# A second attention layer with its source score inside a product, its division on GpSimd and its relu on VectorE

## What was changed

The source weights become column 128 of the Wh weights, so each of the four Wh products gives 129 columns and the four products with `src_w` are gone; Wh now fills two PSUM banks. ScalarE copies Wh with its source column to SBUF, and then adds that column to the destination scores in four passes, from PSUM to `t_s` in SBUF; VectorE adds the mask there. GpSimd multiplies P by the reciprocal sums before the transpose of P, which moves from frame lag 3 to 4. ScalarE's four relu passes are gone; VectorE takes relu and the sum with x in one pass from PSUM, in a single bank. The copy of x by DMA ahead of the node sums is gone, and TensorE reads x itself. `BEHIND` goes from 5 to 6, the last lag of TensorE from 8 to 10, and all frames of the layer are written out rather than looped.

```diff
-            mark(v.tensor_copy(m.wc[:, :], bank(5, D)))
+            mark(v.tensor_copy(m.wc[:, 0:D], bank(5, D)))
...
-            mark(v.tensor_copy(m.src_w[:, :], bank(2, D)))
+            mark(v.tensor_copy(m.wc[:, D:D + 1], bank(2, D)[:, 0:1]))
...
-BEHIND = 5
+BEHIND = 6
...
-        T_B, PT_B, WH_B, S_B, MEAN_B, O_B = 0, 1, 2, 3, 5, 6
+        T_B, PT_B, WH_B, S_B, MEAN_B, O_B = 0, 1, 2, 4, 6, 7
+        MEAN, O = bk[:, MEAN_B, 0:GRAPHS], bk[:, O_B, :]
+        wh_src = bk[:, WH_B:WH_B + 2, 0:2 * (D + 1)].rearrange("p b (j n) -> p b j n", j=2)
+        p_norm = m.h_s
         block = ctx.enter_context(nc.Block())
...
-                if f.live(0):
-                    s, k = f.group(), f.slot(0, 4)
-                    if f.past(0, 4):
-                        sp.wait_ge(s_read, GRP * (s - 3))
-                    sp.dma_start(m.mask[:, k, :], grp(m.MASK, s)).then_inc(mask_in[k], 16)
-                if f.live(8):
-                    s, k = f.group(8), f.slot(8, 4)
-                    sp.wait_ge(x_done, s + 1)
-                    hold(sp, m)
-                    if f.past(8, 4):
-                        sp.wait_ge(mean_done, s - 3)
-                    sp.dma_start(m.x_copy[:, k, :], grp(m.X, s)).then_inc(x_copied[k], 16)
-
-            run_frames(sp, step, 8, 4)
+                s, k = f.group(), f.slot(0, 4)
+                if f.past(0, 4):
+                    sp.wait_ge(s_read, GRP * (s - 3))
+                sp.dma_start(m.mask[:, k, :], grp(m.MASK, s)).then_inc(mask_in[k], 16)
+
+            run_straight(step, 0)
...
+                if f.live(4):
+                    s, q = f.group(4), f.slot(4, 2)
+                    pool.wait_ge(rden_done, s + 1)
+                    if f.past(4, 2):
+                        pool.wait_ge(pt_done, s - 1)
+                    for j in range(GRP):
+                        c = slice(j * D, (j + 1) * D)
+                        i = pool.tensor_scalar(p_norm[:, q, c], m.p_s[:, q, c], m.rden[:, q, j:j + 1],
+                                               m.nought[:, :], ALU.mult, ALU.add)
+                    i.then_inc(pn_ready, 1)
+
+            run_straight(step, 4)
...
+                if f.live(4):
+                    s, q = f.group(4), f.slot(4, 2)
+                    pe.wait_ge(pn_ready, s + 1)
+                    if f.past(4, 1):
                         pe.wait_ge(pT_copied, s)
-                    transpose_graphs(pe, bk[:, PT_B, :], m.p_s[:, q, :], m.ident, pt_done)
+                    transpose_graphs(pe, bk[:, PT_B, :], p_norm[:, q, :], m.ident, pt_done)
                 if f.live(1):
                     s, q = f.group(1), f.slot(1, 2)
                     pe.wait_ge(zT_copied, s + 1)
                     if f.past(1, 2):
-                        pe.wait_ge(s_read, GRP * (s - 1))
-                    pe.matmul(bk[:, S_B + q, :], m.dst_w[:, :], m.zT[:, q, :], start=True, stop=False)
-                    for j in range(GRP):
-                        c = slice(j * D, (j + 1) * D)
-                        i = pe.matmul(bk[:, S_B + q, c], m.zT[:, q, c], m.src_w[:, :], start=False, stop=j == GRP - 1)
-                    i.then_inc(s_done, 1)
+                        pe.wait_ge(t_ready, s - 1)
+                    pe.matmul(bk[:, S_B + q, :], m.dst_w[:, :], m.zT[:, q, :], start=True, stop=True).then_inc(s_done, 1)
                     if f.past(1, 1):
                         pe.wait_ge(wh_copied, s)
                     for j in range(GRP):
-                        c = slice(j * D, (j + 1) * D)
-                        i = pe.matmul(bk[:, WH_B, c], m.zT[:, q, c], m.wc[:, :], start=True, stop=True)
+                        i = pe.matmul(wh_src[:, j // 2, j % 2, :], m.zT[:, q, j * D:(j + 1) * D], m.wc[:, :],
+                                      start=True, stop=True)
                     i.then_inc(wh_done, 1)
...
                     pe.wait_ge(pT_copied, s + 1)
-                    if f.past(3, 2):
-                        pe.wait_ge(h_done, s - 1)
+                    if f.past(4, 1):
+                        pe.wait_ge(x_done, s)
                     for j in range(GRP):
                         c = slice(j * D, (j + 1) * D)
-                        i = pe.matmul(bk[:, O_B + q, c], m.pT[:, q, c], m.xv[:, k, j, D:2 * D],
-                                      start=True, stop=True)
+                        i = pe.matmul(O[:, c], m.pT[:, q, c], m.xv[:, k, j, D:2 * D], start=True, stop=True)
...
-                if f.live(8):
-                    s, k = f.group(8), f.slot(8, 4)
-                    pe.wait_ge(x_copied[k], 16 * (f.it - 1))
-                    p = f.pair(8 + f.k % 2)
+                if f.live(10):
+                    s = f.group(10)
+                    p = f.pair(10 + f.k % 2)
                     pe.wait_ge(rstd_done, (p + BEHIND + 1) * Rstd.STEPS)
+                    pe.wait_ge(x_done, s + 1)
                     for j in range(GRP):
-                        i = pe.matmul(bk[:, MEAN_B, bass.ds(s * GRP + j, 1)], m.x_copy[:, k, j * D:(j + 1) * D],
+                        i = pe.matmul(MEAN[:, bass.ds(s * GRP + j, 1)], m.X[:, bass.ds(s * W + j * D, D)],
                                       before_and_after(both.rstd, p, 1, GRP * (f.k % 2) + j, 1), start=True, stop=True)
                     i.then_inc(mean_done, 1)
 
-            run_frames(pe, step, 8, 1)
...
-                    act.wait_ge(o_done, s + 1)
-                    act.wait_ge(rden_done, s + 1)
+                    act.wait_ge(pt_done, s + 1)
                     if f.past(4, 2):
-                        act.wait_ge(x_done, s - 1)
-                    for j in range(GRP):
-                        c = slice(j * D, (j + 1) * D)
-                        i = act.activation(m.h_s[:, q, c], bk[:, O_B + q, c], ACT.Relu,
-                                           scale=m.rden[:, q, j:j + 1])
-                    i.then_inc(h_done, 1)
-                if f.live(3):
-                    s, q = f.group(3), f.slot(3, 2)
-                    act.wait_ge(pt_done, s + 1)
-                    if f.past(3, 2):
                         act.wait_ge(o_done, s - 1)
                     act.copy(m.pT[:, q, :], bk[:, PT_B, :]).then_inc(pT_copied, 1)
-                if f.live(2):
-                    s, q = f.group(2), f.slot(2, 2)
-                    act.wait_ge(l_ready, s + 1)
-                    if f.past(2, 2):
-                        act.wait_ge(pt_done, s - 1)
-                    if f.past(2, 2):
-                        act.wait_ge(rden_done, s - 1)
-                    softmax_rows(act, m, q, p_ready, m.sums)
                 if f.live(1):
                     s, k = f.group(1), f.slot(1, 4)
                     act.wait_ge(wh_done, s + 1)
                     if f.past(1, 4):
                         act.wait_ge(o_done, s - 3)
-                    act.copy(m.xv[:, k, :, D:2 * D], by_graph(bk[:, WH_B, :])).then_inc(wh_copied, 1)
-
-            run_frames(act, step, 4, 4)
+                    act.copy(m.xv[:, k, :, D:].rearrange("p (b j) n -> p b j n", b=2), wh_src).then_inc(wh_copied, 1)
+                if f.live(1):
+                    s, q, k = f.group(1), f.slot(1, 2), f.slot(1, 4)
+                    act.wait_ge(wh_copied, s + 1)
+                    if f.past(1, 2):
+                        act.wait_ge(l_ready, s - 1)
+                    for j in range(GRP):
+                        c = slice(j * D, (j + 1) * D)
+                        i = act.activation(m.t_s[:, q, c], bk[:, S_B + q, c], ACT.Identity, bias=m.xv[:, k, j, 2 * D:])
+                    i.then_inc(t_ready, 1)
+                if f.live(2):
+                    s, q = f.group(2), f.slot(2, 2)
+                    act.wait_ge(l_ready, s + 1)
+                    if f.past(2, 2):
+                        act.wait_ge(pn_ready, s - 1)
+                    for j in range(GRP):
+                        c = slice(j * D, (j + 1) * D)
+                        i = act.activation(m.p_s[:, q, c], m.l_s[:, q, c], ACT.Exp,
+                                           bias=m.nmax[:, q, j:j + 1], scale=-1.0, accum_out=m.sums[:, q, j:j + 1])
+                    i.then_inc(p_ready, 1)
+
+            run_straight(step, 4)
 
...
                 if f.live(7):
                     s, q = f.group(7), f.slot(7, 2)
                     v.wait_ge(p_ready, s + 1)
                     if f.past(7, 2):
-                        v.wait_ge(h_done, s - 1)
+                        v.wait_ge(pn_ready, s - 1)
                     v.reciprocal(m.rden[:, q, :], m.sums[:, q, :]).then_inc(rden_done, 1)
...
                     s, q, k = f.group(5), f.slot(5, 2), f.slot(5, 4)
-                    v.wait_ge(s_done, s + 1)
-                    if f.past(5, 2):
-                        v.wait_ge(l_ready, s - 1)
-                    v.wait_ge(mask_in[k], 16 * (f.it - (f.k == 0)))
-                    hold(v, m)
+                    v.wait_ge(t_ready, s + 1)
+                    v.wait_ge(mask_in[k], 16 * (s // 4 + 1))
                     for j in range(GRP):
```

(86 more changed lines are left out.)

2 lines of the change are left out of this document (removed).

## The program it belongs to

```python
x = x + L0_gnn(layernorm(x), adj, ...)
x = x + L0_ffn(layernorm(x), ...)
x = x + L1_gnn(layernorm(x), adj, W, a)
x = x + L1_ffn(layernorm(x), ...)          # experts, top 2 of 8

def L1_gnn(h, adj, W, a):
    Wh = einsum('bnf,fo->bno', h, W)
    src = Wh @ a[:128, 0]
    dst = Wh @ a[128:, 0]
    e = leaky_relu(src[:, :, None] + dst[:, None, :], 0.2)
    scores = where(adj > 0, e, -9e15)
    attention = softmax(scores, axis=2)
    return relu(einsum('bij,bjo->bio', attention, Wh))
```

## Baseline

| | before |
|---|---|
| median of 3 runs | 757.15 us (752.74 to 757.96) |
| profiled execution, its time | 758.18 us |
| its span on the core | 756.4 us |
| granted TensorE clock, mean | 0.946 |
| busy: PE / DVE / ACT / POOL | 669.5 / 638.8 / 466.5 / 329.1 us |
| score pass of the second attention (L928), first to last start | 286.4 to 441.6 us |

### One profiled run, no edit

How to read it: one execution, slowest core, us unless ns; L and a number is a source line. 1 busy time by engine, 2 the same in 40 slices (tenths; PEclk the granted TensorE clock), 3 DMA queues, 4 the chain that set the end, 5 groups by cost and what they waited for, 6 DMA issues and landing times. The chain is left out here.

```text
span 756.4 us, 20178 instructions
## 1 busy us (share of the span) xinstructions
PE 669.5 (89%) x5049; PEld 613.0 (81%) x5050; DVE 638.8 (84%) x2605; ACT 466.5 (62%) x1159; POOL 329.1 (44%) x516
## 2 busy tenths in 40 slices
PE   3799999999959879999999984899999999999990
PEld 3588888888749768889898873899999888888990
DVE  2879999999989989988888784357998889888998
ACT  0287787787848747877778760336565545555563
POOL 0456556566024545433434101244646544555542
PEclk9799999999959989999999995899999999999995
DMA  6773344221200000222212220233344333343433
GB/s 202 214 198 105 109 134 125 62 63 42 62 2 1 0 29 29 85 72 78 83 69 76 79 75 0 103 102 110 126 143 134 120 120 123 113 123 111 146 91 98
DMA packets 90920, 71.02 MB, mean 94 GB/s; under 512 B 6508, under 2 KB 82038, under 8 KB 90742
## 3 DMA queue, kind: packets, MB, share of 16 engines
q1 hardware_dynamic: 89844, 70.22, 29.6%
q10 hardware_dynamic: 1026, 0.27, 0.2%
HBM read 28.98 MB, written 8.45 MB: 49 GB/s over the span
## 5 line engine op out<-in xcount | busy, mean ns | idle before, releaser
L293 POOL TENSOR_SCALAR sb_z<-sb_X,sb_rstd_both,sb_shift_both 128x128 f32<-128x128 f32 x256 | 123.0, 493 | 125.3 <-PE banks L286 41.5
L1188 PE MATMUL banks<-sb_zT,sb_MASK 128*128 128x128 f32 x1024 | 138.1, 279 | 11.3 <-DVE sb_MASK L1280 11.3
L1262 ACT ACTIVATE sb_uT<-banks 128x512 f32<-128x512 f32 x128 | 76.4, 597 | 103.7 <-PE banks L1188 103.6
L1188 PEld LDWEIGHTS banks<-sb_zT,sb_MASK 128*128 128x128 f32 x1024 | 126.0, 194 | 14.1 <-issue 10.3
L1201 PE MATMUL banks<-sb_w2x,sb_uT 128*128 x1024 | 136.5, 276 | 0.4
L293 POOL TENSOR_SCALAR sb_z<-sb_X,sb_rstd,sb_shift 128x128 f32<-128x128 f32 x128 | 95.9, 760 | 92.0 <-PE banks L286 45.7
L1201 PEld LDWEIGHTS banks<-sb_w2x,sb_uT 128*128 128x128 f32 x1024 | 124.6, 192 | 2.6 <-issue 2.3
L1163 POOL TENSOR_TENSOR sb_xv<-sb_z,sb_e_s 128x512 f32<-128x512 f32 x32 | 41.9, 1311 | 136.9 <-issue 109.4
L301 ACT ACTIVATE sb_p_s<-sb_l_s,sb_nmax 128x128 f32<-128x128 f32 x256 | 91.5, 410 | 3.2 <-DVE sb_l_s L936 2.4
L286 PE MATMUL banks<-sb_consts,sb_z 128*128 128x128 f32 x384 | 60.8, 283 | 9.3 <-POOL sb_z L293 6.5
L1280 DVE COPY sb_MASK<-sb_w1x 128x256 f32 x132 | 55.3, 482 | 14.3 <-issue 8.4
(11 more groups left out here) (195 smaller groups left out, 1504.2 us busy)
## 6 DMA issues: line engine op xcount, KB each, us to landing
sb_MASK<-sb_w1x SPq DMA_DIRECT2D x124, 128.0 KB, 2.0
sb_X<-in_x SPq DMA_DIRECT2D x32, 256.0 KB, 3.0
sb_adj_in<-in_adj SPq DMA_DIRECT2D x32, 256.0 KB, 3.4
sb_x_copy<-sb_X SPq DMA_DIRECT2D x32, 256.0 KB, 2.3
sb_e_s<-d_b SPq DMA_DIRECT2D x32, 256.0 KB, 3.4
out_x<-sb_adj_in SPq DMA_DIRECT2D x32, 256.0 KB, 2.3
sb_MASK<-sb_mask SPq DMA_DIRECT2D x32, 128.0 KB, 3.0
sb_mask<-sb_MASK SPq DMA_DIRECT2D x32, 128.0 KB, 2.0
```

The source lines that it names most:

```text
L293: i = pool.tensor_scalar(z[:, j * D:(j + 1) * D], m.X[:, bass.ds(s * W + j * D, D)], rstd[:, j:j + 1], shift[:, j:j + 1], ALU.mult, ALU.add)
L1188: i = pe.matmul(bk[:, H_B + j % 2, n * P:(n + 1) * P], m.w1_top[:, q, TOPK * j + n // CH, (n % CH) * P:(n % CH + 1) * P], m.zT[:, q, j * D ...
L1262: act.activation(m.g_s[:, j % 2, :], bk[:, H_B + j % 2, :], ACT.Gelu).then_inc(g_ready, 1)
```

## Expected

The prediction took the busy times of four engines, 4.1 to 4.9 us a frame, plus hand-offs as the bound on the second attention. It summed 757 - 15 + 4 = 746 us, with 734 to 760 us to hold 8 times in 10.

## On the chip

The edit cost 30.5% of the run time.

| | before | after |
|---|---|---|
| median | 757.01 us (752.74 to 757.96) | 987.45 us (985.68 to 988.0) |
| ratio, with its 95% interval | | 1.3054 (1.3002 to 1.3107) |
| span of the profiled execution | 756.4 us | 985.1 us |
| score pass of the second attention, first to last start | 286.4 to 441.6 us | 286.4 to 655.6 us |
| from the last score pass to the end of the span | 314.8 us | 329.5 us |

The kernel became 30.5% slower. The two spans differ by 228.7 us. Of these 369.2 - 155.2 = 214.0 us lie between the first and the last score pass, and 329.5 - 314.8 = 14.7 us behind it. The stages ahead did not move. A group of four graphs took 155.2/31 = 5.0 us on average before and 369.2/31 = 11.9 us after.

The account below looks back on a forecast made before the run.

Parts of the forecast that it names:

- TensorE sets the pace, and without the source products its frame is 0.89 us shorter: Second attention: TensorE, busy throughout, loses four source products of 0.89 us, so alone needs 4.37 us a frame instead of 5.26.
- Four engines at 4.1 to 4.9 us with their hand-offs give a frame of about 4.7 us: Second attention: four engines between 4.1 and 4.9 us, plus hand-offs, make a frame about 4.7 us, 0.5 us less.
- GpSimd doubles, 4.4 to 4.9 us a frame: Second attention: GpSimd's busy time rises from 2.2 us a frame to 4.4, or 4.9 if four passes always take 2.47 us.
- The prediction's way to the slower side: GpSimd's passes lengthen to 760 ns, eight make a 6.1 us frame, kernel about 786 us; slower by over 1% had 0.14.
- ScalarE's and VectorE's work stays about the same: Second attention: swapped passes are of similar size, so ScalarE stays near 4.1 us a frame and VectorE near 4.5 us.
- Half a microsecond a frame is saved, 15 us in all: Second attention: a frame 0.5 us shorter, over some 30 frames, takes 15 us off the kernel.
- Two more frames at the end give back 4 us: End of the second attention: two more frames of lag, each with little in it, cost about 4 us.

## Review

### Why the prediction was wrong

**The main cause.** The kernel lost 230 us because the change closes a ring of waits through three engines, each of which takes its instructions in the order of the code. The product P x Wh goes into one PSUM bank and waits for VectorE to empty it with its sum into x; that sum stands, in VectorE's order, behind a score pass of a later group; and that score pass waits, through ScalarE's copy and addition, for Wh products that TensorE issues just ahead of the waiting product. One turn of this ring took 13.64 us and moved the pipeline on by one group of four graphs, where a group took 5.26 us in the loop before. Moving the sum one frame earlier in VectorE's order, with all work kept, took the kernel from 987.5 to 819.5 us; giving the product two banks, with the order kept, took it to 820.6 us. A second ring lay behind the first: the division on GpSimd, which the transpose of P now waits for, needs the reciprocal of the row sums, and this stood first in VectorE's frame, behind the previous frame's sum and statistics. With the reciprocal and the sum both moved to an earlier frame, the kernel took 769.5 us; with the reciprocal alone moved, 992.2 us.

Step by step:

- *TensorE sets the pace, and without the source products its frame is 0.89 us shorter.* The products did leave, but the pace is not set by an engine's own work any more. In the changed kernel TensorE had 34.88 of 50 us and still waited 4.85 us in every frame. With both instructions moved, TensorE had 17.73 of 20 us, 4.5 us a frame, so there the shorter work was real.
- *Four engines at 4.1 to 4.9 us with their hand-offs give a frame of about 4.7 us.* **This is the step that failed.** It adds up what each engine does and allows a little for hand-offs. It did not follow one product round the engines to see which group's event each one waits for. By the trace the round takes 10.25 us at first and 13.64 us with the node sums and the lower clock, and it moves one group on. The lag numbers and the single bank stood in the diff, and the sum of the links could have been made from the trace of the kernel before: TensorE's 4.4 us (its frame of 5.26 us less 0.89), ScalarE's copy of Wh of 0.61 us, four passes of 1.15 us, and VectorE's 2.75 us from the first score pass through the leaky relu to the end of the sum (383.34 to 386.09 us). That is an estimate of 8.9 us a frame at the full clock, already far over 4.7 us.
- *GpSimd doubles, 4.4 to 4.9 us a frame.* Too high as a price and not the limit: four passes of either kind took 1.74 us in the changed kernel, 3.5 us a frame; with reciprocal and sum moved GpSimd had 15.61 of 20 us, 3.9 us a frame, with fours of up to 2.55 us. Of its idle time in the changed kernel, 221.1 us were a wait for the reciprocal. The prediction's way to the slower side, passes of 760 ns and 786 us in all, did not happen; the division took 456 ns. The kernel became slower by far more and for another reason.
- *ScalarE's and VectorE's work stays about the same.* It did: ScalarE was busy for 474.8 us after against 466.5 before, VectorE for 640.8 against 638.8. That told nothing of the time. That the addition lies between the Wh products and the score pass mattered: with the source score back on TensorE, and the late sum and the single bank kept, the kernel took 855.8 us.
- *Half a microsecond a frame is saved, 15 us in all.* Even with both rings opened the frame was 5.0 us, where the prediction had 4.7, and the stretch from the first to the last score pass 153.9 us against 155.2 before. VectorE was then the fullest engine, with 18.26 of 20 us, and TensorE waited 19.8 us in all for its sum, which stands behind statistics of 2.74 us in every second frame.
- *Two more frames at the end give back 4 us.* Too low. From the last score pass to the first product of the experts it took 35.1 us before (441.6 to 476.7), 48.7 us in the changed kernel (655.6 to 704.3) and 45.1 us with both instructions moved (441.6 to 486.7). TensorE's timelines at the end of the layer show where, first in the kernel before and then in the changed one:

```profile
444.19 1.16 PE L829 MATMUL banks<-sb_xv,sb_pT 128*128 128x128 f32 x8 [0.68 <-ACT sb_pT L869]
...
447.30 1.16 PE L829 MATMUL banks<-sb_xv,sb_pT 128*128 128x128 f32 x8 [0.67 <-ACT sb_pT L869]
448.30 1.84 PE L838 MATMUL banks<-sb_rstd_both,sb_x_copy 128*128 128x1 f32 x16
```

```profile
657.71 2.05 PE L830 MATMUL banks<-sb_xv,sb_pT 128*128 128x128 f32 x8 [4.81 <-DVE sb_X L940]
...
668.09 2.08 PE L830 MATMUL banks<-sb_xv,sb_pT 128*128 128x128 f32 x8 [0.67 <-ACT sb_pT L858]
...
673.30 2.08 PE L830 MATMUL banks<-sb_xv,sb_pT 128*128 128x128 f32 x8 [0.68 <-ACT sb_pT L858]
675.17 11.94 PE L838 MATMUL banks<-sb_rstd_both,sb_X 128*128 128x1 f32 x56
687.99 0.57 PE L992 MATMUL banks<-sb_wr,sb_node_sums 128*128 128x8 f32 x2 [0.88 <-PEq L737]
...
704.35 0.98 PE L1182 MATMUL banks<-sb_zT,sb_MASK 128*128 128x128 f32 x3 [1.74 <-DVE sb_MASK L1274]
```

Behind the last score pass four products with Wh start in the changed kernel, the last of them 5.2 us apart (668.09 to 673.30); before there were two, 3.1 us apart. From the last score pass to the leftover node sums it took 6.7 us before (to 448.30, at a clock of 1.00), 19.6 us in the changed kernel (to 675.17, at 0.50) and 14.4 us with both instructions moved (to 456.01, at 0.56). So 12.9 and 7.7 us of the loss lie here, in a longer drain at the lower clock. The leftover node sums, 56 instructions in 11.94 us, and the router behind them add little: 29.2 us to the experts against 28.4 us before, and 30.7 us with both moved. No run changed `BEHIND` or the lags of the node sums and of the transpose of P, so how much of this is the lags and how much the clock is not shown.

The Trainium skill has the sign that was there to be read after the fact: "Perfetto Trace Analysis", section "Optimization Strategy", says that the same gap repeating on the engine that should be saturated can mean that there isn't enough SBUF or PSUM for the next tile. The trace agrees: the gap was 4.85 us in each frame, and with a second bank TensorE's wait for the sum fell from 136.6 us in all to 7.0 us.

### What to carry to other kernels

When a change moves steps between engines in a software pipeline, add up rings and not only engines: follow one buffer from its writer to the reader that frees it, through every instruction that stands ahead of that reader in its engine's order, and count by how many groups one turn moves on. It took both the single bank and the later lag to close the ring here: putting back either the older lag or the second bank took away 167 of 230 us. A page on which no engine is full and the largest wait names an engine that is itself waiting asks for this, and not for a faster engine.

### What the runs showed of the hardware

The clock made the ring worse. Before the node sums joined, a turn was 10.25 us at a granted clock of 0.84; with them the clock went to about 0.61, the destination scores from 1.11 to 1.91 us and the Wh products from 1.05 to 1.93 us, and a turn was 13.64 us, although the node sums themselves are 1.71 us. TensorE's part of a turn, 8.82 us at a granted clock of 0.51, took 4.60 us at 1.00 when reciprocal and sum were moved (385.19 to 389.79 us). At the full clock the closed ring would thus be about 9.4 us a turn, an estimate (13.64 - 8.82 + 4.60), against 5.26 us a frame before: about half of what a turn lost is the waits themselves, and half is the clock that fell with them. Moving the sum ahead of 0.96 us of other work on VectorE took 1.0 us off TensorE's wait, but the frames went to 12.51 and 11.38 us in turn, because the clock moved too.

GpSimd's passes of 128x128 float32, doubled in number, did not become longer: 465 ns for z and 456 ns for the division on average, against 493 ns for z before.
